# TensorE's order in an attention loop: three shape changes per tile, and other column splits

**Profiler page.** One profiled execution on the slowest core, in us unless ns is written; L12 is line 12 of the kernel. 1 busy time (PEld: TensorE's weight loads), 2 busy tenths in 40 slices (PEclk: granted clock), 3 DMA queues, 4 the chain that ended last, 5 costly groups with the idle time before them and its releaser, 6 DMA issues.

```text
span 434.8 us, 9491 instructions; the slowest of 8 cores (432.1 to 434.8 us)
## 1 busy us (share of the span) xinstructions
PE 412.8 (95%) x3165; PEld 150.1 (35%) x3165; DVE 373.3 (86%) x1102; ACT 376.9 (87%) x627; POOL 335.2 (77%) x281
## 2 busy tenths in 40 slices
PE   6979987699999999999999999999999999999995
PEld 3655822233332333333233323333333233333343
DVE  4897798779999999999999999999989899997873
ACT  2746897579999999999999999999999999997751
POOL 5031588769888988898889888888989898887760
PEclk9999996579999999999999999999999999999998
DMA  6997338100101101010101010101010101001100
GB/s 175 285 338 280 72 89 178 47 6 11 38 20 25 29 18 36 13 35 11 38 12 37 9 38 12 35 11 42 7 44 2 45 10 38 1 10 40 34 2 8
DMA packets 25159, 23.75 MB, mean 55 GB/s; under 512 B 18681, under 2 KB 21795, under 8 KB 24600
## 3 DMA queue, kind: packets, MB, share of 16 engines
q1 hardware_dynamic: 25112, 23.16, 19.8%
HBM read 19.55 MB, written 3.51 MB: 53 GB/s over the span
## 4 chain that ended last, share of the span: by engine, by line
PE 81%; DVE 7%; SPq 5%; DMA 3%; ACT 2%; issue 1%; DVEq 0%; ACTq 0%
PE o_ps L1250 27%; PE t_ps L1227 14%; PE s_ps L1195 13%; PE t_ps L1234 12%; PE s_ps L1203 5%; PE s_ps L1227 2%; PE s_ps L1111 2%; SPq L424 2%; SPq L385 1%; DMA x_rows<-in_x 1%; PE s_ps L1144 1%; DVE o_rows L1021 1%; PE s_ps L1212 1%; PE t_ps L1296 1%; ACT ring L747 1%
## 5 line engine op out<-in xcount | busy, mean ns | idle before, releaser
L564 POOL TENSOR_TENSOR ring<-ring,adj_sb 124x682 f32<-124x682 f32 (+1 forms) x176 | 286.6, 1629 | 50.0 <-ACT ring L747 47.8
L747 ACT ACTIVATE ring<-t_ps 124x842 f32<-124x842 f32 x176 | 154.2, 876 | 16.8 <-PE t_ps L1234 12.1
L1250 PE MATMUL o_ps<-ring,v_sb 124*9 124x339 f32 (+4 forms) x1408 | 133.3, 450 | 0.9 <-DVE ring L1009 0.8
L988 DVE CUSTOM_DVE_ANT_0 diff<-s_ps,diff 128x512 f32<-128x512 f32 x171 | 117.2, 686 | 2.4 <-issue 2.4
L1227 PE MATMUL t_ps<-q_ops,k_ops 64*128 64x512 f16 (+1 forms) x440 | 109.9, 390 | 0.4 <-ACT ring L747 0.2
L687 ACT ACTIVATE diff<-s_ps 128x512 f32<-128x512 f32 x171 | 102.5, 599 | 4.2 <-PE s_ps L1195 3.2
L978 DVE TENSOR_REDUCE part_max<-s_ps 128x1 f32<-128x330 f32 x171 | 84.7, 495 | 0.9 <-PE s_ps L1203 0.8
L1212 PE MATMUL s_ps<-k_ops,q_ops 63*128 63x512 f16 x171 | 76.9, 450 | 0.9 <-DVE part_max L988 0.5
L1195 PE MATMUL s_ps<-pair_ops,q_ops 63*128 63x512 f16 x171 | 74.8, 437 | 1.0 <-ACT diff L687 1.0
L1009 DVE TENSOR_TENSOR ring<-s_ps,adj_sb 124x512 f32<-124x512 f32 x88 | 60.8, 691 | 13.4 <-ACT s_ps L752 12.4
L1009 DVE TENSOR_TENSOR ring<-t_ps,adj_sb 124x512 f32<-124x512 f32 x88 | 60.7, 689 | 12.7 <-ACT t_ps L752 11.6
(11 more groups left out here) (210 smaller groups left out, 350.2 us busy)
## 6 DMA issues: line engine op xcount, KB each, us to landing
adj_sb<-in_adj_t SPq DMA_DIRECT2D x2, 2708.0 KB, 23.9
k_ops<-k_split SPq DMA_DIRECT2D x68, 42.3 KB, 1.9
q_ops<-q_split SPq DMA_DIRECT2D x32, 84.6 KB, 2.4
adj_sb<-in_adj_t SPq DMA_DIRECT2D x1, 2031.0 KB, 33.6
ring<-in_wqk SPq DMA_DIRECT2D x1, 1024.0 KB, 11.4
ring<-in_adj_mine SPq DMA_DIRECT2D x1, 1001.0 KB, 11.2
v_sb<-v_rows SPq DMA_DIRECT2D x17, 47.6 KB
o_cols<-o_sb SPq DMA_DIRECT2D x45, 11.9 KB
```

The costliest lines, as they stand in the source:

```text
L564: tt(probs[t][A, cols], probs[t][A, cols], adj[A, t, cols], ALU.mult).then_inc(pool_probs, 1)
L747: nc.scalar.activation(probs[i][A, 0:EDGES[2]], pair_ps[A, 0:EDGES[2]], ACT.Exp, scale=SCALE).then_inc(exp_done, 1)
L988: nc.vector.tensor_tensor_reduce(out=d, in0=max_ps(m)[0][1], in1=d, scale=1.0, scalar=LOWEST, op0=ALU.add, op1=ALU.max, accum_out=part_max ...
L1250: ins = mm(o_ps[32 * c:32 * c + VROW, at:at + w], v_sb[b][0:ROWS, t * VROW:(t + 1) * VROW], probs[t][0:ROWS, c0:c0 + w], start=t == 0, sto ...
```

**Starting point.**

- Time, median of 3 runs: 437.21 us (436.82 to 438.52)
- Profiled execution, its own time: 436.72 us
- Its span, slowest core: 434.8 us
- Busy: PE, DVE, ACT, POOL: 412.8, 373.3, 376.9, 335.2 us
- Mean granted TensorE clock, that core: 0.969

**Reference program.**

```python
def _L1_gnn_ref(x, spatial_encoding, edge_encoding, Wq, Wk, Wv, Wo):   # both encodings are adj
    n, d = x.shape                       # 1354, 128
    h = Wq.shape[0] // d                 # 8
    q = (x @ Wq.T).reshape(d, n, h)
    k = (x @ Wk.T).reshape(d, n, h)
    v = (x @ Wv.T).reshape(d, n, h)
    a = jnp.einsum('dnh,dmh->dnm', q, k) * d ** (-0.5)
    a = jax.nn.softmax(a + spatial_encoding + edge_encoding, axis=2)
    return jnp.einsum('dnm,dmh->dnh', a, v).reshape(n, h * d) @ Wo.T

h = jnp.maximum(_layernorm(x, axis=-1), 0.0)
x = x + _L0_gnn_ref(h, adj, L0_gnn_weight, L0_gnn_bias)     # a graph layer, the setup here
h = jnp.maximum(_layernorm(x, axis=-1), 0.0)
x = x + _L1_gnn_ref(h, adj, adj, ...)
```

**Change tried.** Pairs of keys go from 512 to 430, so that 494 single keys are left where it was 330. The three banks hold 512, 410 and 432 columns (before: 512, 330 and 512). The columns that get the adjacency on TensorE go from 160 to 240; GpSimd's product keeps its 682 columns. TensorE's turn begins with the adds and the weighted sum and ends with the first two banks of the next tile; the third bank and the single keys swap halves of the array.

```diff
-PAIRS = 512
+PAIRS = 430
-EDGES = (0, BANK, N - BANK, N)
-ADDED = 160
+EDGES = (0, BANK, 922, N)
+ADDED = 240
...
+        def tile_behind(h, i):
+            g = (h - 1) * TILES + i + 1
+            return (1 + g // TILES, g % TILES) if g < HEADS * TILES else None
...
-                mm(single_ps, max_queries(h, s, GROUPS[0]), k_ops[h % 3][0:MAX_ROWS, 2 * PAIRS:N], start=True, stop=True).then_inc(singles_ready, 1)
+                g = GROUPS[1]
+                mm(single_ps, max_queries(h, s, g), k_ops[h % 3][g:g + MAX_ROWS, 2 * PAIRS:N], start=True, stop=True).then_inc(singles_ready, 1)
...
-                rows = slice(GROUPS[c > 0], GROUPS[c > 0] + SCORE_ROWS)
+                rows = slice(GROUPS[c == 1], GROUPS[c == 1] + SCORE_ROWS)
                 ins = mm(bank[:, 0:w], k_ops[h % 3][rows, t::TILES], q_ops[h % 3][rows, c0:c0 + w], start=True, stop=c != 1)
-                if c == 1:
-                    if h == 1:
-                        pe.wait_ge(ident_half_set, 1)
-                        pe.wait_ge(adj_split, t + 1)
-                    for part in range(2):
-                        ins = mm(bank[:, ADDED_AT - c0:w], ident_half[0:ROWS, :], adj_halves[0:ROWS, t, part * ADDED:(part + 1) * ADDED],
-                                 start=False, stop=part == 1)
-                if c:
+                if c == 2:
                     ins.then_inc(shifted_ready, 1)
+            def add_adjacency(h, t):
+                ...
+                ins.then_inc(shifted_ready, 1)
...
             for h in range(1, HEADS + 1):
                 for i in range(TILES):
                     ahead, pairs = after_tile(h, i), pairs_beside(h, i)
-                    if h > 1 or i:
-                        shifted_third(h, i, 0)
-                        shifted_third(h, i, 1)
+                    add_adjacency(h, i)
+                    for tile in sums_beside(h, i):
+                        weighted_sum(*tile)
+                    if h == 1 and 1 <= i < LAG:
+                        extra_sum(i - 1)
                     if ahead:
                         diff_scores(*ahead)
                     if pairs:
                         even_scores(*pairs)
+                    shifted_third(h, i, 2)
                     if ahead:
                         single_scores(*ahead)
-                    shifted_third(h, i, 2)
-                    for tile in sums_beside(h, i):
-                        weighted_sum(*tile)
-                    if h == 1 and 1 <= i < LAG:
-                        extra_sum(i - 1)
+                    following = tile_behind(h, i)
+                    if following:
+                        shifted_third(*following, 0)
+                        shifted_third(*following, 1)
```

More of the change, by code:

```diff
@@ L1225, in shifted_third @@
                 bank = third_ps[(h * TILES + t) % 2] if c == 2 else t_ps[:, c, :]
-                rows = slice(GROUPS[c > 0], GROUPS[c > 0] + SCORE_ROWS)
+                rows = slice(GROUPS[c == 1], GROUPS[c == 1] + SCORE_ROWS)
                 ins = mm(bank[:, 0:w], k_ops[h % 3][rows, t::TILES], q_ops[h % 3][rows, c0:c0 + w], start=True, stop=c != 1)
-                if c == 1:
-                    if h == 1:
-                        pe.wait_ge(ident_half_set, 1)
-                        pe.wait_ge(adj_split, t + 1)
-                    for part in range(2):
-                        ins = mm(bank[:, ADDED_AT - c0:w], ident_half[0:ROWS, :], adj_halves[0:ROWS, t, part * ADDED:(part + 1) * ADDED],
-                                 start=False, stop=part == 1)
-                if c:
-                    ins.then_inc(shifted_ready, 1)
+                if c == 2:
+                    ins.then_inc(shifted_ready, 1)
+            def add_adjacency(h, t):
+                if h == 1:
+                    pe.wait_ge(ident_half_set, 1)
+                    pe.wait_ge(adj_split, t + 1)
+                c0, w = EXP_COLS[1]
+                for part in range(2):
+                    ins = mm(t_ps[:, 1, ADDED_AT - c0:w], ident_half[0:ROWS, :], adj_halves[0:ROWS, t, part * ADDED:(part + 1) * ADDED],
+                             start=False, stop=part == 1)
+                ins.then_inc(shifted_ready, 1)
             def weighted_sum(h, t):
```

**After the run.** Run time went up by 1.4%.

The changed kernel takes 443.44 us (442.50 to 444.04, 4 runs), against 437.01 us for the kernel before in the same runs: a ratio of 1.0135 (95% interval 1.0105 to 1.0165). It is slower by 1.35%, with 1 outside the interval; the range of the prediction ended at 440. The profiled execution took 442.50 us, its slowest core spans 440.7 us (before 434.8).

A forecast was written before the change was run, and what follows sets the result against it. A circle of first banks, adds and exponential at 1.84 us a tile was to replace TensorE's queue as limit: 9 us gained, less 4 to 5 for copies and 0 to 3 for setup, giving 433 us (80% range 426 to 440).

The forecast's parts named there:

- The ordinary tile: In the loop, a circle of first banks, adds, exponential and overwritten banks limits a tile at 1.84 us, gaining 0.05 us.
- The copy of a head's sums: In each of 15 heads, ScalarE's copy has less slack ahead of the exponential: 0.3 us, 4 to 5 us in all.
- The setup: Before the loop, GpSimd's longer split of the adjacency, behind a slack of about 4 us, costs 0 to 3 us.
- The strongest way to be slower: Loop circle of 1.9 us or more, setup and copies paid in full: about 443 us; chance of slower 0.19.

**Why the prediction was wrong.**

The main cause: the new order does gain in the ordinary tile, 1.88 to 1.83 us, but once in each head TensorE waits 0.64 us for ScalarE's copy of the sums of the head before, which takes that gain away; and the wider split of the adjacency on GpSimd starts the loop 4 to 5 us late, which is most of the net loss. Copying half a tile earlier alone gave 436.3 us instead of 443.4, leaving out one of the four passes of the split alone gave 439.0, both together 431.0, against 437.6 for the kernel before.

- **The ordinary tile: right.** The prediction said that a circle of first banks, adds, exponential and overwritten banks would replace TensorE's queue as the limit, at 1.84 us a tile. It measured 1.83. A second circle, found later, ties with it in this kernel: pair scores, relu, third exponential, first exponential, next banks, adds, sums, 3.66 us over two tiles (0.43 + 0.43 + 0.45 + 1.00 + 0.36 + 0.31 + 0.68). Each shows alone in tiles where the other has room: the first exponential starts 0.47 us behind the adds (312.36 to 312.83), or 0.45 behind the third exponential (310.56 to 311.01). So the number held, for a reason that is only half of the cause. The gain was counted as 9 us over 170 tiles; eight tiles of a head have it, 0.52 us a head, about 8 us in 15 heads.
- **The copy of a head's sums: the first step that failed.** It was put at 0.3 us a head, from ScalarE's slack alone, and TensorE's own wait for the copy at nothing. The fifth tile of a head lost 0.51 us (1.92 to 2.43). The sums moved to the front of TensorE's turn, and the first sums of a head may not start before the last head's are copied out of the same bank. ScalarE starts that copy 0.47 us behind the adds and ends it at 0.92; the sums, due at 0.31, start at 1.01. TensorE stood idle 0.64 us at each of 14 heads, 8.9 us in all. With the copy moved half a tile ahead, and ScalarE's work unchanged, that idle time vanished and 7.1 us came back; what the prediction had counted, the delay of the exponential by the copy, is the 0.21 us a head that stayed.
- **The setup: the second step, a size.** The prediction let the split grow by 0.4 to 0.9 us in each of nine tiles, set a slack of about 4 us against it, and counted 0 to 3 us. The slack was right: before the change TensorE's first sums began 4.0 to 4.9 us, by core, after the values that GpSimd weights behind the split were there. But a tile of the split grew by 0.82 us, close to the upper end (3.09 to 3.91 from one to the next), so that by the medians of all eight cores the split ended 7.4 us later, TensorE's first sums, which now wait for the weighted values, start 3.4 us later, and the second head 4.2 us later. The remaining 0.8 may come from what now stands behind those sums in TensorE's turn, which they used to close; that was not tested. ScalarE's waits for the shifts, 3.3 us, are a second path from the same split to the loop. It ends about 0.56 us earlier, since TensorE waits that long for the weighted values alone; no run took the two apart. With one pass less the second head starts 3.5 us earlier by these medians, and with the old sizes in the new order 3.8 us.
- **The strongest way to be slower** was given as 443 us, close to what came, with the setup and the copies paid in full. Its other half, a circle of 1.9 us or more, did not happen, so that the match of the number is luck.
- **What the sizes do.** With the order alone and the old sizes the kernel takes 440.9 us: a head is 21.12 us there, 0.23 longer than with the new sizes. Of this, 0.17 us is the fifth tile (2.60), where TensorE waits 0.81 us in front of the sums instead of 0.64; the rest is spread over the other tiles, whose circle over two tiles, through ScalarE's three operations at 512 and 842 columns, takes 1.84 us a tile. So the sizes help the loop of the new order, and hurt in the setup.

**What to carry to other kernels.**

When an engine's queue is put in another order, list for each moved block what it waits for in the rare turns too (first of a head, last of a head), since a block that moves to the front of the turn takes its rare waits with it and nothing ahead of it covers them. Count circles over two turns as well as one, above all through an in-order engine that serves several producers. For a longer job in the setup, multiply the growth of one piece by the number of pieces and set it against the slack that the trace shows (here 7.4 us against 4.0 to 4.9); then look for a second path from the same job, since shortening only one of two that end close together gives back little.

**What the runs showed of the hardware that was not expected.**

In the new order two score matmuls follow each other closely: behind the third bank's 432 columns the next start came 0.19 us later where nothing was waited for (309.94 to 310.13), while between the first banks' 512 columns and the adds, which use the whole array, 0.31 us passed there (310.13 to 310.44), 0.08 more than the same pace would make of 512 columns. The Trainium skill's page "TensorEngine Tiling (Array Packing)", section "Key Properties", says that a change of tiling mode drains the engine; the 0.08 us agree with that, though no run separates a drain from the load of the next weights, which starts only at 310.43.
